# A graph attention layer: the edge-row transfers and their register load on ACT's queue in place of SP's

**Trace summary.** One profiled execution on the slowest core, in us unless ns is written; L12 is line 12 of the kernel. 1 busy time (PEld: TensorE's weight loads), 2 busy tenths in 40 slices (PEclk: granted clock), 3 DMA queues, 4 the chain that ended last, 5 costly groups with the idle time before them and its releaser, 6 DMA issues.

```text
span 742.5 us, 22145 instructions
## 1 busy us (share of the span) xinstructions
PE 659.2 (89%) x5575; PEld 584.2 (79%) x5575; DVE 598.1 (81%) x2578; ACT 580.8 (78%) x1676; POOL 493.4 (66%) x521
## 2 busy tenths in 40 slices
PE   1026988999999989999989999989999999999986
PEld 1015977988987878888978898877988988888854
DVE  3134667989988978999988989778999999989793
ACT  0015987998888978999969999877999999889632
POOL 3577777777777777777777777765777777772000
PEclk9999997999998998999999999989999999999998
DMA  1445777587776877777767778757777887786233
GB/s 32 67 115 136 175 166 170 121 187 184 179 184 159 186 181 163 177 177 180 177 160 181 179 184 188 183 134 163 190 184 181 185 192 183 175 187 163 71 89 77
DMA packets 211713, 118.14 MB, mean 159 GB/s; under 512 B 86619, under 2 KB 203388, under 8 KB 211568
## 3 DMA queue, kind: packets, MB, share of 16 engines
q1 hardware_dynamic: 194672, 82.96, 45.7%
q0 software_dynamic: 16896, 33.58, 21.4%
HBM read 89.68 MB, written 26.76 MB: 157 GB/s over the span
## 4 chain that ended last, share of the span: by engine, by line
PE 48%; SPq 19%; DMA 11%; issue 8%; DVE 8%; ACT 3%; POOL 2%; ACTq 0%; DVEq 0%; POOLq 0%
PE p_out L1214 10%; PE p_out L1217 9%; PE p_h L1234 9%; SPq L649 7%; PE p_att L1257 6%; PE p_src L1265 4%; DMA xs<-in_x_dram,idx 4%; PE p_att L1252 3%; SPq L646 3%; PE p_node L1270 3%; DMA xn<-in_x_dram 2%; SPq L636 2%; PE p_h L1240 2%; SPq L708 2%; SPq L655 2%
## 5 line engine op out<-in xcount | busy, mean ns | idle before, releaser
L748 POOL DMA_INDIRECT xs<-in_x_dram,idx x500 | 477.7, 955 | 163.8 <-issue 144.7
L1126 ACT ACTIVATE rs<-xs,negmean 128x128 f32<-128x128 f32 x500 | 160.7, 401 | 109.2 <-DVE negmean L879 104.0
L1217 PEld LDWEIGHTS p_out<-v,mask 128*100 128x100 f32 x944 | 121.5, 172 | 65.0 <-issue 64.4
L865 DVE BATCH_NORM_STATS2 moments<-xs 128x6 f32<-128x128 f32 x500 | 133.6, 282 | 43.6 <-DMA xs<-in_x_dram,idx 32.5
L1130 ACT ACTIVATE rn<-xn,negmean 100x128 f32<-100x128 f32 x500 | 158.9, 396 | 0.0
L1234 PE MATMUL p_h<-w_h,rsT 128*128 128x132 f32 x1000 | 143.6, 290 | 9.6 <-ACT efT L1163 9.6
L869 DVE BATCH_NORM_STATS2 moments<-xn 100x6 f32<-100x128 f32 x500 | 121.5, 277 | 35.0 <-DMA xn<-in_x_dram 34.5
L1234 PEld LDWEIGHTS p_h<-w_h,rsT 128*128 128x128 f32 x1000 | 130.9, 202 | 10.2 <-issue 10.2
L1214 PE MATMUL p_out<-xn,ident 100*100 100x512 f32 x236 | 132.0, 642 | 4.7 <-ACT o L1149 4.6
L1217 PE MATMUL p_out<-v,mask 128*100 128x128 f32 x944 | 127.3, 279 | 0.0
L1257 PE MATMUL p_att<-w_tgt,rnT 128*100 128x4 f32 x1000 | 108.3, 231 | 0.0
(11 more groups left out here) (122 smaller groups left out, 756.7 us busy)
## 6 DMA issues: line engine op xcount, KB each, us to landing
xn<-in_x_dram SPq DMA_DIRECT2D x125, 200.0 KB
out_dram<-o SPq DMA_DIRECT2D x125, 200.0 KB
ef<-in_edge_attr_dram SPq DMA_DIRECT2D x500, 32.0 KB
rel_row<-relative_node_scratch SPq DMA_DIRECT2D x125, 100.0 KB
xs<-in_x_dram,idx POOLq DMA_INDIRECT x500
same_as_before_scratch<-hs SPq DMA_DIRECT2D x4, 252.0 KB
flags<-same_as_before_scratch SPq DMA_DIRECT2D x25, 40.3 KB
hs<-in_dst_dram SPq DMA_DIRECT2D x1, 195.3 KB
```

Of the source, the lines that this page charges most:

```text
L748: gp.indirect_dma_start(out=xs[:, s.at % GB, i, :], out_offset=None, in_=x, in_offset=bass.IndirectOffsetOnAxis(ap=idx[:, b, u:u + 1], axis=0)
L865: nc.vector.bn_stats(flat[:, u, 0, :], xs[:, s.at % GB, i, :]).then_inc(stats_raw, 1)
L1126: last = nc.scalar.activation(rs[:, s.at % SHORT, i, :], xs[:, s.at % GB, i, :], ACT.Relu, scale=2.0, bias=negmean2[:, s.at % SHORT, i, 0:1])
L1217: last = nc.tensor.matmul(sums_bank[0:NT, i, :], mask[:, s.at % SHORT, i, :], v[:, s.at % SHORT, i, :], start=False, stop=i == GU - 1)
```

**Starting point.**

- time, median of 3 runs: 736.92 us (736.57 to 741.36)
- the profiled execution: 744.2 us, span 742.5 us
- mean granted TensorE clock: 0.964
- busy: PE, PEld, DVE, ACT, POOL: 659.2, 584.2, 598.1, 580.8, 493.4 us
- DMA: 118.14 MB, mean 159 GB/s
- transfers of the edges' rows: 500 of 32 KB, issued by SP

**Task.**

```python
h = jnp.maximum(_layernorm(x, axis=-1), 0.0)
# the attention layer, with node_features = h
h = (node_features @ W_node.T).reshape(num_nodes, H, HD)
e = (edge_features @ W_edge.T).reshape(num_edges, H, HD)
att = jnp.sum(jnp.concatenate([h[src], h[tgt], e], axis=-1) * a, axis=-1)
att = jnp.where(att > 0, att, 0.2 * att)
m = jnp.maximum(segment_max(att, tgt), 0.0)
ex = jnp.exp(att - m[tgt])
denom = segment_sum(ex, tgt) + (num_edges - deg)[:, None] * jnp.exp(-m)
w = ex / denom[tgt]
h_prime = segment_sum(w[:, :, None] * h[src], tgt)
x = x + h_prime
```

**Modification.** The register load and the four transfers of a step's edges leave SP's stream and stand in ACT's. The first three groups are issued by ACT ahead of its pipeline; afterwards the group for step t + 3 is issued in ACT's step t, after the exponentials where a step has them, and ahead of the ReLUs. The rows, the buffers and the waits for free places are the same.

```diff
--- before.py
+++ after.py
@@ -638,16 +638,6 @@
                              ).then_inc(node_loaded[s.at % LONG], 16)
 
 
-            start_registers = [sp.alloc_register(f"start{u}") for u in range(GU)]
-
-            def load_edges(s):
-
-                wait(sp, edge_T, s.value(1, 1 - GB))
-                sp.load(start_registers, starts[0:1, bass.ds(s.value(GU), GU)])
-                for u in range(GU):
-                    start = sp.snap(start_registers[u], min_val=0, max_val=E - P)
-                    sp.dma_start(ef[:, s.at % GB, u, :], edge[bass.ds(start, P), :]).then_inc(edge_loaded[s.at % GB], 16)
-
             def load_rows(s):
 
 
@@ -679,9 +669,6 @@
                 load_nodes(s)
             sp.wait_ge(starts_stored, 16)
             sp.dma_start(starts[:, :], start_scratch.rearrange("(a u) -> a u", a=1)).then_inc(starts_loaded, 16)
-            sp.wait_ge(starts_loaded, 16)
-            for s in early_groups:
-                load_edges(s)
             sp.wait_ge(relbf_ready, 1)
             sp.dma_start(rel_scratch.rearrange("(c p e) -> p c e", c=UC, p=UP), rel_bf[:, :, :]).then_inc(rel_stored, 16)
             sp.wait_ge(rel_stored, 16)
@@ -1117,6 +1103,20 @@
 
         @windows_path.scalar
         def _(act):
+            start_registers = [act.alloc_register(f"start{u}") for u in range(GU)]
+
+            def load_edges(s):
+
+                wait(act, edge_T, s.value(1, 1 - GB))
+                act.load(start_registers, starts[0:1, bass.ds(s.value(GU), GU)])
+                for u in range(GU):
+                    start = act.snap(start_registers[u], min_val=0, max_val=E - P)
+                    act.dma_start(ef[:, s.at % GB, u, :], edge[bass.ds(start, P), :]).then_inc(edge_loaded[s.at % GB], 16)
+
+            act.wait_ge(starts_loaded, 16)
+            for s in [Step(None, n) for n in range(AHEAD)]:
+                load_edges(s)
+
             def relu_rows(s):
 
                 b, us = place(s)
@@ -1139,6 +1139,8 @@
                     nc.scalar.activation(em[:, :], mseg[:, :], ACT.Exp, scale=-1.0).then_inc(em_ready, 1)
                     act.wait_ge(diff_ready, t.turns(GB, 1, -1))
                     nc.scalar.activation(ex[:, :], diff[:, :], ACT.Exp).then_inc(ex_ready, 1)
+                if within(t + AHEAD):
+                    load_edges(t + AHEAD)
                 if within(t):
                     relu_rows(t)
                 s = t + -COPIED
```

**Outcome.** The kernel now needs 4.0% more time.

The changed kernel took 766.97 us, median of 4 runs (764.29 to 769.83), against 736.75 us (4 runs, 734.5 to 741.36) for the kernel before: ratio 1.0403, 95% interval 1.034 to 1.0465. The profiled execution has a span of 765.4 us.

The account below looks back on a forecast made before the run. The prediction took ACT's instruction stream to become the limit: 2.2 plus 3.35 us, some 5.6 us a step against about 5.3 us, so 125 x 0.35 = 44 us more, about 780 us, range 712 to 930 us.

Parts of the forecast that it names:

- TensorE bounds the kernel, so that SP's relief is worth little: Whole kernel: TensorE is busy 648.74 of 682 us, so even a perfect SP returns at most 33 us.
- ACT's stream runs ahead of its arithmetic and so hides most of the cost: ACT's steps: copies already handed over can cover the issues; without overlap, over 300 us more, about 1,040 us in all.
- The size of what moved: SP's edge part per step, moved to ACT: 1.03 us with wait and register load plus 2.32 us issues, 3.35 us.
- ACT's stream would become too long in sum: ACT's stream, each step: assumed 2.2 us own plus 3.35 us moved, some 5.6 against about 5.3 us; 44 us more.
- the loss is the same in each step: The loop's 125 steps: each loses 0.35 us on ACT's stream, 44 us in all.
- The strongest way to the other side: ACT's run-ahead hides the issues wholly, SP holds nothing up, some 25 of 33 us return: 712 us; faster by over 1% 0.24.

**Why the prediction came out: the time right, the step behind it wrong.**

The prediction was 780 us with a range of 712 to 930 us, slower; the measured time was 766.97 us, 4.0% slower.

**The main cause.** The four issues and the register load stand in ACT's instruction stream directly ahead of the ReLUs, where less arithmetic has been handed over to ACT than they take. ACT runs dry, its ReLUs and the copy of the sums behind them come late, and TensorE, which was the limit, waits: its wait for that copy grew from 4.6 us in 5 cases to 23.9 us in 37, 19.3 of the 22.9 us between the two traces. That the place does it is shown by a kernel that keeps the load and the issues on ACT and only puts them behind the eight ReLUs: 737.24 us, ratio 0.998 (0.994 to 1.002) to the kernel before. There the ReLUs cover the issues, and the load is shorter too, 0.41 us in the median against 0.89 us.

**That TensorE bounds the kernel, so that SP's relief is worth little: right.** The prediction read this from TensorE's 648.74 us of work in 682 us, against the 19% of the chain that SP held. In the kernel before, the median ordinary step took 4.79 us; with no edge issues at all in the pipeline, on any engine (the rows of the first five groups used again), it took 4.79 us as well, and the whole kernel 729.14 us. The relief was worth at most some 9 us. A share of the chain is not the time that comes back when its owner is relieved.

**That ACT's stream runs ahead of its arithmetic and so hides most of the cost: right.** Unhidden, 3.35 us a step would have meant some 1,040 us. In the trace after, the issues run under the copies of the step, and the ordinary step grew by 0.28 us in the median, not by 2.5 us.

**The size of what moved: a little high.** The prediction took 3.35 us from one group on SP, and that group was a long one: from the load's start to the end of the last issue it took 2.92 us on SP in the median of 80 groups, and 2.98 us on ACT in the changed kernel.

**That ACT's stream would become too long in sum (2.2 us of its own and 3.35 us moved, in every step): this step failed.** The stream is not a sum of fixed terms. In the changed kernel, in 54 of the 77 steps without a jump, the load began 0.12 us after TensorE's transposes of the step's nodes, for which a copy just ahead of it waits: the stream had waited for TensorE. With the load and issues behind the ReLUs the ordinary step was 4.79 us. What is short is the cover at that place: from the load's start the load and issues took 2.98 us in the median, and the arithmetic handed over ended after 2.59 us. With the load and issues behind the ReLUs, in one such step, the load started at 306.4, the issues were through at 308.72 and the ReLUs ran until 309.31. A second load of 0.32 us at the uncovered place cost some 22 us more over the kernel (787.00 and 790.98 us), a good half of the 40 us that it takes.

The sum itself was also added up wrongly: 2.2 and 3.35 are 5.55 us, 0.27 us over the 5.28 us a step that 660 us in 125 steps give, and so 34 us and not 44. That either figure came near the measured growth (in the mean over 80 steps of the loop from 419.1 / 80 = 5.24 us to 442.8 / 80 = 5.54 us, 0.30 us) was luck, as the 2.2 us were assumed.

The Trainium skill, "TensorE: Matmul & The Clock Gate", in its paragraph on engine queue depths under "Architectural detail: the array is 16× 32×32, not 1× 128×128", gives ScalarE a strictly ordered queue of 8 instructions. The traces show more. Of the arithmetic that stands ahead of the load in ACT's program, more than eight instructions had not started when the load began in 44 of the 80 steps with the load behind the ReLUs (up to eleven), and in 7 of 80 in the changed kernel (up to ten, six in the median). So a full queue of eight is not what held the changed kernel's stream back ahead of the load; the wait for TensorE did in 54 of 77 steps, and for the others no cause is shown.

**That the loss is the same in each step: wrong as well.** A third to a half of it lies where the loop jumps back: 8.1 of the 23.7 us by which 80 steps of the loop grew in the traces, and half by the time of a run below. The kernel before has the jump and the fall of the clock too, but shorter: its three jump steps take 32.5 us together, those of the changed kernel 40.6 us. With only the 4 groups of the turns' first steps given back to SP the kernel took 749.85 us, 12.6 us less than a repeat of the changed kernel beside it (762.41 us).

**The strongest way to the other side**, that ACT's run-ahead hides all and 712 us come out, did not come. With the load and issues behind the ReLUs, where it hides nearly all, the time is that of before (737.24 us), since SP was not what TensorE waited for.

**What stays open.** With the issues at the end of ACT's step, ahead of the jump, the jump steps fell to 32.9 us and the other 77 steps kept their mean, but the last 20 steps took 6.3 us more, and the kernel needed 764.77 us. Three of those last steps ran at a mean granted clock of 0.77 over 7.5 us; why ACT fell behind just there was not isolated. Nor is it known why the register load takes longer ahead of the ReLUs than behind them, so it stays open how much of the gain of moving it behind them is the cover and how much the shorter load.

**What to carry to other kernels.**

An issue or a register load moved onto a busy compute engine is paid only where the arithmetic already handed over to that engine ends before the issues do; so put it right behind the longest run of instructions that wait for nothing, and not first in a step, where a loop's jump has emptied the engine. Before giving a queue relief, look at whether the bounding engine waits for it: its step time in undisturbed stretches (here 4.79 us before and with no edge issues) says more than the queue's share of the chain.

**What the runs showed of the hardware.**

The register load's time depends on its place. It took 0.89 us in the median (0.31 to 1.49) ahead of the ReLUs on ACT, 0.62 us on SP before, and 0.41 us on ACT behind the ReLUs; of two loads in a row on ACT the first took 0.88 us and the second 0.32 us. So most of the longer figure looks like a wait that the first load carries, and its cause is not settled here.

The profile lists a second hardware queue after the change. The kernel moves the same bytes (118.05 MB against 118.14 MB), so its mean rate, 154 GB/s against 159 GB/s before, only follows the longer time. The Trainium skill, "DMA: Bandwidth & Descriptors", says in its list of advice that spreading transfers over issuing engines saves only issue time, as all run on the same 16 DMA engines; no run here tests it.
